# Second modulation by single-column products, gate and up rows dealt across partitions, and loads issued behind the transposes

## The edit

In the last iteration, each of the three second modulation rows becomes 16 products of a 128x128 block of `w_mod` (as the stationary operand) with one column of the activated conditioning vector, which give columns at once. Two of the three are placed ahead of the attention products of units 13 and 14, the third in unit 15. The gate row is spread over all partitions by a product of a matrix of ones with four diagonal blocks. The first two rows at the head of the kernel are computed in the same way. No row is copied by ScalarE and turned by TensorE any more.

Gate and up rows are dealt so that partition p holds rows 4p to 4p+3, which share one int32 word, one scale and one zero; one load of each serves all four blocks, and four shifts with different amounts replace one. The second norm's blocks are taken with the same stride. The loads of `w_mod` and of chunk 0 are issued whole behind the transposes of units 12 to 14 (the ones that the sync queue issues in units 11, 12 and 13), not between them. On VectorE, the dequantising of chunk 0's up weights moves behind the first two splits, and that of chunk 1's gate weights moves behind the last attention product.

```diff
+def in_blocks(ap):
+    return ap.rearrange("p (a f) -> p f a", f=KT)
...
-    s4 = place("s4", [P, 2, 2, KT, P], F16)
-    z4 = place("z4", [P, 2, 2, KT, P], F16)
+    s4 = place("s4", [P, 2, 2, P], F16)
+    z4 = place("z4", [P, 2, 2, P], F16)
...
-    q4 = place("q4", [P, 2, 2, KT, P], I32)
+    q4 = place("q4", [P, 2, 2, P], I32)
+    at[0] = wo_raw_at + G * H * 4
...
+            def load_wmod2(j, m):
+
+                sp.dma_start(wmod2[:, j, :, :], wm[:, m, :, :]).then_inc(mod_loaded[m], 16)
...
-                for k in range(KT):
-                    src = qw[m][k * ROWS:(k + 1) * ROWS, cols]
-                    sp.dma_start(q4[:, par, m, k, 0:width],
-                                 src.unsqueeze(1).to_broadcast([ROWS, PACK, width])
-                                 ).then_inc(gu_loaded[par], 16)
-                sp.dma_start(s4[:, par, m, :, 0:width],
-                             sc[m][:, cols].unsqueeze(0).to_broadcast([P, KT, width])
+                sp.dma_start(q4[:, par, m, 0:width],
+                             qw[m][:, cols].unsqueeze(1).to_broadcast([H // PACK, PACK // KT, width])
                              ).then_inc(gu_loaded[par], 16)
-                sp.dma_start(z4[:, par, m, :, 0:width],
-                             z_at[m][:, cols].unsqueeze(0).to_broadcast([P, KT, width])
+                sp.dma_start(s4[:, par, m, 0:width],
+                             sc[m][:, cols].unsqueeze(1).to_broadcast([KT, P // KT, width])
+                             ).then_inc(gu_loaded[par], 16)
+                sp.dma_start(z4[:, par, m, 0:width],
+                             z_at[m][:, cols].unsqueeze(1).to_broadcast([KT, P // KT, width])
                              ).then_inc(gu_loaded[par], 16)
 
             def unit(it, n, final):
@@ -562,17 +569,17 @@
                 if nxt < UNITS or not final:
                     for g in range(G):
                         turn(it, nxt, g)
-                        if final and NT + G - 1 <= n < NT + G + 2:
-
-                            j = n - (NT + G - 1)
-                            sp.wait_ge(proj_done, PAIRS * NF)
-                            sp.dma_start(wmod2[:, j, g, :], w_mod.rearrange("(k p) (m n) -> p m k n", p=P, m=6)
-                                         [:, (4, 3, 5)[j], g, :]).then_inc(mod_loaded[(4, 3, 5)[j]], 16)
-                        if final and n == UNITS - 2 and g % 2 == 1:
-                            sp.wait_ge(proj_done, PAIRS * NF)
-                            sp.wait_ge(wo_ready, PAIRS * 2 * G + G)
-                            sp.wait_ge(z1_stored, 3 * 16)
-                            load_gu(0, g // 2)
+                if final and n == NT + G - 1:
+                    sp.wait_ge(proj_done, PAIRS * NF)
+                    load_wmod2(0, 4)
+                    load_wmod2(1, 3)
+                if final and n == NT + G:
+                    sp.wait_ge(wo_ready, PAIRS * 2 * G + G)
+                    sp.wait_ge(z1_stored, 3 * 16)
+                    load_gu(0, 0)
+                    load_wmod2(2, 5)
+                if final and n == NT + G + 1:
+                    load_gu(0, 1)
...
-            def move_row(n, rows):
-
-                act.wait_ge(mod_row_done, n + 1)
-                nc.scalar.activation(rows[0:1, n % 2, :], ps[0:1, 4 + n % 2, :], ACT.Copy).then_inc(mod_row_moved, 1)
-
...
-                for j in range(3):
-                    act.wait_ge(row2_done, j + 1)
-                    nc.scalar.activation(mod_rows2[0:1, j, :], ps[0:1, ROW_BANKS[j], :], ACT.Copy
-                                         ).then_inc(row2_moved, 1)
-                hi_weights(0, 0)
-                hi_weights(0, 1)
                 act.wait_ge(gate_b_done, 1)
                 nc.scalar.activation(gate_b[:, :], ps[:, GATE_B_BANK, :], ACT.Copy).then_inc(gate_b_row, 1)
 
@@ -947,6 +941,7 @@
                 act.wait_ge(cols2_step, 2)
                 second_norm(0)
                 second_norm(1)
+                hi_weights(0, 0)
 
             def unit(it, n, final):
                 hd, i = n // NT, n % NT
@@ -978,6 +973,7 @@
             for n in range(UNITS):
                 unit(PAIRS - 1, n, True)
 
+            hi_weights(0, 1)
             second_norm(2)
             second_norm(3)
...
+                dve.tensor_scalar(gu_shifts[:, 0:1], shifts[:, 0:1], 4, 2, ALU.bitwise_and, ALU.logical_shift_left
+                                  ).then_inc(shifts_ready, 1)
+                dve.wait_ge(shifts_ready, 1)
+                for f in range(1, KT):
+                    dve.tensor_scalar(gu_shifts[:, f:f + 1], gu_shifts[:, 0:1], 4 * f, None, ALU.bitwise_or
+                                      ).then_inc(shifts_ready, 1)
...
+            def dequantise_gu(c, m):
+
+                par, width, n = c % 2, width_of(c), 2 * c + m
+                of = lambda ap: ap[:, 0:KT * width].rearrange("p (f n) -> p f n", f=KT)
+                all_blocks = lambda ap: ap[:, par, m, 0:width].unsqueeze(1).to_broadcast([P, KT, width])
+                dve.wait_ge(gu_loaded[par], (c // 2 + 1) * 16 * 2 * 3)
+                if n == 0:
+                    dve.wait_ge(shifts_ready, KT)
 
                 dve.wait_ge(wf_ready, n + 4)
-                if buffer_free is not None:
-                    dve.wait_ge(wf_split, buffer_free)
-                dve.tensor_scalar(of(nib[0:rows, 0:size]), q, shifts[0:rows, 0:1], 15, ALU.logical_shift_right,
+                if c > 0:
+                    dve.wait_ge(wf_split, n - 1)
+                for f in range(KT):
+                    ins = dve.tensor_scalar(of(nib)[:, f, :], q4[:, par, m, 0:width], gu_shifts[:, f:f + 1], 15,
+                                            ALU.logical_shift_right, ALU.bitwise_and)
+                ins.then_inc(dq_step, 1)
+                dve.wait_ge(dq_step, 2 * n + 1)
+                dve.tensor_tensor(of(dif), of(nib), all_blocks(z4), ALU.subtract).then_inc(dq_step, 1)
+                dve.wait_ge(dq_step, 2 * n + 2)
+                dve.tensor_tensor(of(wf[:, m, :]), of(dif), all_blocks(s4), ALU.mult).then_inc(wf_ready, 1)
...
             def second_columns():
-                dve.wait_ge(cols2_done, 1)
+                dve.wait_ge(cols2_done, 2)
                 dve.tensor_scalar(mod_cols[:, 2, :], ps[:, COLS2_BANK, 0:KT], 1.0, None, ALU.add
                                   ).then_inc(cols2_step, 1)
                 dve.tensor_copy(mod_cols[:, 3, :], ps[:, COLS2_BANK, KT:2 * KT]).then_inc(cols2_step, 1)
+
+            def gate_diagonal():
+
+                dve.wait_ge(gate_col_done, 1)
+                dve.tensor_tensor(gate_diag[:, :, :], ident[:, :].unsqueeze(1).to_broadcast([P, KT, P]),
+                                  ps[:, GATE_B_BANK, 2 * KT:3 * KT].unsqueeze(2).to_broadcast([P, KT, P]),
+                                  ALU.mult).then_inc(gate_diag_ready, 1)
 
             def unit(it, n, final):
                 hd, i = n // NT, n % NT
@@ -1363,17 +1376,18 @@
                         add_product(it, n, final)
                 else:
                     out_lo(it, n - 1)
+                    second_columns()
+                    gate_diagonal()
                     dequantise_gu(0, 0)
-                    dequantise_gu(0, 1)
                     add_product(it, n - 1, final)
-                    second_columns()
                     split_rows(1, 0, ln_f2)
                     split_rows(1, 1, ln_f2)
-                    dequantise_gu(1, 0)
+                    dequantise_gu(0, 1)
                     out_lo(it, n)
                     split_rows(1, 2, ln_f2)
                     split_rows(1, 3, ln_f2)
                     add_product(it, n, final)
+                    dequantise_gu(1, 0)
                     dequantise_gu(1, 1)
 
             for it in range(PAIRS - 1):
@@ -1436,19 +1450,21 @@
                     ins = pe.matmul(out_ap, l_lo, r_hi, start=False, stop=(n == len(terms) - 1))
                 return ins
 
+            def modulation_column(j, blocks, w, bank):
+
+                for f in range(KT):
+                    for k in range(KT):
+                        ins = pe.matmul(ps[:, bank, j * KT + f:j * KT + f + 1], blocks(w[:, j, k, :])[:, f, :],
+                                        silu_c[:, k:k + 1], start=(k == 0), stop=(k == KT - 1))
+                return ins
+
+            def in_order(ap):
+                return ap.rearrange("p (f n) -> p f n", f=KT)
+
             def modulation_columns():
-
                 for j, m in enumerate((1, 0)):
                     pe.wait_ge(mod_loaded[m], 16)
-                    for k in range(KT):
-                        ins = pe.matmul(ps[0:1, 4 + j, :], silu_c[:, k:k + 1], wmod[:, j, k, :],
-                                        start=(k == 0), stop=(k == KT - 1))
-                    ins.then_inc(mod_row_done, 1)
-                for j in range(2):
-                    pe.wait_ge(mod_row_moved, j + 1)
-                    for f in range(KT):
```

(83 more changed lines are left out.)

## What the kernel has to compute

```python
mod = (_silu(L0_c) @ L0_wmod).reshape(L0_c.shape[0], 6, 1, -1)
sa, ca, ga, sb, cb, gb = (mod[:, 0], mod[:, 1], mod[:, 2], mod[:, 3], mod[:, 4], mod[:, 5])
ga = (2 * (ga >= 0) - 1) * jnp.maximum(jnp.abs(ga), 0.25)
gb = (2 * (gb >= 0) - 1) * jnp.maximum(jnp.abs(gb), 0.25)
h = _layernorm(x, axis=-1) * (1 + ca) + sa
x = x + ga * _L0_attn_ref(h, L0_attn_w_qkv, L0_attn_w_o)
h = _layernorm(x, axis=-1) * (1 + cb) + sb
x = x + gb * _L0_ffn_ref(h, ...)
...
# one gate, up or down weight: 8 rows in one int32, scale and zero shared by 128 rows
q = qweight[k // PACK, :] >> (k % PACK * 4)[:, None] & 15
z = zeros[:, n // PACK] >> (n % PACK * 4)[None, :] & 15
zp = (z.astype(jnp.float32) + 1.0) * s
g = k // groupsize
return q.astype(jnp.float32) * s[g] - zp[g]
...
inter = gate * jax.nn.sigmoid(gate) * up
out = (inter @ Wd).astype(jnp.float16)
```

## The kernel as it stood

| what | value |
|---|---|
| time, median of 3 runs | 1102.57 us (1101.28 to 1104.44) |
| the profiled execution: its time, its span | 1100.18 us, 1098.4 us |
| TensorE busy | 1069.6 us (97%) |
| VectorE busy | 768.3 us (70%) |
| ScalarE busy | 576.0 us (52%) |
| GpSimd busy | 478.1 us (44%) |
| TensorE's share of the chain that ended last | 88% |

### Its profile

The page is one execution under the profiler, slowest core; times in us unless marked ns, Lnnn a source line. Parts: engine busy times, 40 slices in busy tenths (PEclk is TensorE's granted clock), DMA queues, the critical chain, the costliest instruction groups (busy, mean ns, idle before and its releaser), DMA issues.

```text
span 1098.4 us, 15592 instructions
## 1 busy us (share of the span) xinstructions
PE 1069.6 (97%) x5078; PEld 813.2 (74%) x5078; DVE 768.3 (70%) x1753; ACT 576.0 (52%) x1090; POOL 478.1 (44%) x452
## 2 busy tenths in 40 slices
PE   6899999999999999999999999999999989999998
PEld 3687777777887777778877776887777447888786
DVE  6578768784777588668767775777588746767545
ACT  3256657663766476556655664665476623333212
POOL 2372525452524365343435552525352445555321
PEclk9999999999999999999999999999999989999999
DMA  7246655874756476727573875466549852333131
GB/s 262 80 92 148 132 122 105 164 138 88 147 108 139 103 156 133 146 58 147 121 165 72 169 132 110 95 141 136 100 86 185 180 129 63 97 89 94 57 113 77
DMA packets 397153, 134.05 MB, mean 122 GB/s; under 512 B 332210, under 2 KB 386354, under 8 KB 397074
## 3 DMA queue, kind: packets, MB, share of 16 engines
q1 hardware_dynamic: 394914, 129.27, 55.2%
q10 hardware_dynamic: 2160, 3.79, 1.0%
HBM read 55.38 MB, written 2.13 MB: 52 GB/s over the span
## 4 chain that ended last, share of the span: by engine, by line
PE 88%; DVE 4%; DMA 2%; SPq 2%; POOL 1%; ACT 1%; issue 1%; ACTq 0%; DVEq 0%
PE ps L1434 17%; PE ps L1436 17%; PE ps L1435 17%; PE ps L1571 5%; PE ps L1572 5%; PE ps L1573 5%; PE ps L1584 5%; PE ps L1585 5%; PE ps L1586 5%; PE ps L1688 2%; PE ps L1689 2%; PE ps L1690 2%; DMA pt_even<-p 1%; SPq L507 1%; DVE p L1222 1%
## 5 line engine op out<-in xcount | busy, mean ns | idle before, releaser
L859 ACT ACTIVATE rows<-rows,low 128x128 f32<-128x128 f32 (+7 forms) x256 | 196.2, 767 | 99.0 <-DVE low L1201 98.6
L1201 DVE CUSTOM_DVE_ANT_0 rows<-ps,sdist,consts 128x128 f32<-128x128 f32 (+7 forms) x256 | 204.4, 815 | 57.3 <-PE ps L1436 54.4
L1222 DVE SCALAR_TENSOR_TENSOR p<-rows,inv_up,p 128x128 f16<-128x128 f32 (+5 forms) x192 | 178.3, 930 | 19.1 <-ACT p L876 16.7
L876 ACT ACTIVATE p<-rows,inv_up 128x128 f16<-128x128 f32 (+5 forms) x192 | 148.1, 771 | 55.3 <-DVE inv_up L1215 54.4
L690 POOL TENSOR_SCALAR rows<-rows,inv_up 128x128 f32<-128x128 f32 (+3 forms) x64 | 52.4, 818 | 275.8 <-DVE inv_up L1215 275.8
L1434 PE MATMUL ps<-k_hi,q_hi 128*128 128x512 f32 (+4 forms) x384 | 141.5, 369 | 4.0 <-DVE k_lo L1183 2.9
L1434 PE MATMUL ps<-h_hi,w_hi 128*128 128x512 f32 x320 | 129.7, 405 | 4.0 <-DVE h_lo L1091 4.0
L1436 PE MATMUL ps<-k_hi,q_lo 128*128 128x512 f32 (+4 forms) x384 | 131.4, 342 | 0.0
L1435 PE MATMUL ps<-k_lo,q_hi 128*128 128x512 f32 (+4 forms) x384 | 131.3, 342 | 0.0
L1435 PE MATMUL ps<-h_lo,w_hi 128*128 128x512 f32 x320 | 127.1, 397 | 0.0
L1436 PE MATMUL ps<-h_hi,w_lo 128*128 128x512 f32 x320 | 127.0, 397 | 0.0
(11 more groups left out here) (165 smaller groups left out, 2290.2 us busy)
## 6 DMA issues: line engine op xcount, KB each, us to landing
w_raw<-w_qkv_dram SPq DMA_DIRECT2D x72, 256.0 KB, 3.4
wo_raw<-w_o_dram SPq DMA_DIRECT2D x8, 1024.0 KB, 5.8
wmod<-w_mod_dram ACTq DMA_DIRECT2D x3, 1024.0 KB, 7.6
wmod<-w_mod_dram SPq DMA_DIRECT2D x12, 256.0 KB, 3.6
q<-gate_q_dram SPq DMA_DIRECT2D x40, 64.0 KB, 2.4
z<-z SPq DMA_DIRECT2D x20, 128.0 KB, 4.8
q<-up_q_dram SPq DMA_DIRECT2D x40, 64.0 KB, 3.7
qd<-down_q_dram SPq DMA_DIRECT2D x10, 256.0 KB, 3.4
```

What stands on the lines that cost most here:

```text
L859: nc.scalar.activation(e, e, ACT.Exp, scale=-1.0, bias=low[:, i % 2, g:g + 1], accum_out=rowsum[:, i % 2, g:g + 1]).then_inc(exp_done, 1)
L876: ins = nc.scalar.activation(pair_of(h, 0, w), row_of(h, w), ACT.Copy, scale=inv_up[:, i % 2, g:g + 1])
L1201: dve.tensor_tensor_reduce(out=halves(row_of(h, w), nb), in0=ps[:, bank:bank + nb, 0:wb], in1=halves(sdist[:, S - w:S], nb), scale=consts[ ...
L1222: dve.scalar_tensor_tensor(out=pair_of(h, w, 2 * w), in0=row_of(h, w), scalar=inv_up[:, i % 2, g:g + 1], in1=pair_of(h, 0, w), op0=ALU.mul ...
```

## A guess before measuring

TensorE carries 88% of the chain, but VectorE's wait for chunk 0's weights delays the second gate and up product. Tail 14.7 - 5.7 - 2 = 7 us, head some 0.5 us: 1095.0 us, range 1089.5 to 1100.5.

## Measured

Slower: a run takes 0.97% more time than it did.

| kernel | median, us | ratio to the kernel before, 95% interval |
|---|---|---|
| before | 1102.59 | |
| changed | 1112.78 (1111.49 to 1117.14) | 1.0097 [1.0085, 1.0109] |

The change makes the kernel 10.2 us slower. The profiled execution took 1113.89 us with a span of 1112.1 us (before: 1100.18 and 1098.4), 13.7 us more span.

What follows compares the result with a forecast made beforehand.

Steps and rivals of the forecast that it cites:

- VectorE's idle time of 13.89 us: VectorE's wait until chunk 0's weights land at 890.4 us, making everything behind late; forecast: weights there in time.
- Sixteen products cost 2 us, at 0.064 us a record: Price of one single-column modulation set on TensorE: two records a product, at the small turns' step; two sets precede unit 15.
- Unit 14's set fits into its wait for transposes: On TensorE, the modulation set ahead of unit 14's attention was to fit into that unit's wait for transposes.
- The transposes of unit 15 decide when its attention runs: Last probabilities ready at 875.7 us, about 6 us from issue to landing, so attention from about 882.5 to 888.
- The clock was charged to one idle stretch only, at 2 us: In the tail, TensorE idles during GpSimd's longer chain; the lower clock was priced at 2 us.
- The last output product of attention ends near 892.5 us: End of attention on TensorE, forecast near 892.5 us rather than 907.2, which is 14.7 us earlier.
- Some 5.7 us are given back through GpSimd's chain: Between last moments and last low weights, chunk 1's gate weights and their split add about 5.7 us to 5.4 us.
- The head gains 0.5 us: At the kernel's start, shorter products gain some 0.5 us, since VectorE's statistics take over.
- The case forecast for being slower, 1106 us: Products at 0.3 us and whole loads delay units 13 and 14: attention 8 us later, head and clock lose 3; slower 0.06.
- The feed-forward part stays bound by TensorE: The feed-forward part was to remain bound by TensorE; no size was given.

Runs made afterwards that it cites:

- the three edits together: The changed kernel with neighbouring columns in the second modulation, the activations' last low part first on GpSimd, and first modulation as rows again; 1100.60 us, ratio 0.9984.

## Looking back

### Why the prediction was wrong

The forecast was 1095.0 us, 7.6 us faster; measured were 1112.78 us, 10.2 us slower. The main cause of the outcome is the price of the single-column products on TensorE. A set of 16 of them (32 records, one modulation row) was put at 2 us and took 7.2 us, on the chain that ends last, in each of units 13 and 14, the last but two and the last but one of attention. About half of that is the layout: the stationary operands are every fourth float32 column, and with neighbouring columns in their place a set took 3.5 us and the kernel 1107.1 us, 5.7 us less by the medians. The second cause is an order on GpSimd: with the last low part of the activations put ahead of chunk 1's gate weights the kernel took 1108.6 us, 4.2 us less by the medians. With both, and the first modulation as rows again at the head, it took 1100.6 us; with the second modulation's loads in pieces as well, 1098.1 us. These 14.7 us are more than the measured loss, for 32 bytes of shift in SBUF alone make the kernel before 4.4 us faster, at 1097.3 us, and the changed kernel's tensors lie shifted by the same 32 bytes.

Point by point:

- **VectorE's idle time of 13.89 us goes: right.** Chunk 0's weights are there early and VectorE waits for no load of them. It did not bring the end forward, since everything before it had become later.
- **Sixteen products cost 2 us, at 0.064 us a record: the step that failed.** That figure was the step of small turns (transposes by TensorE) whose stationary operand has one row. The column form with 128 rows was not in the trace, but a nearer row was: 16 turns of 128x128 float32 blocks took 1.75 us, 0.109 us a record. The three sets took 7.23, 7.24 and 3.46 us in the chain of waits, 0.226 us a record with a step of 16 bytes and 0.108 to 0.113 with neighbouring columns. Two sets were 5.2 us dearer each than forecast, ahead of unit 15.
- **Unit 14's set fits into its wait for transposes: wrong.** That wait was 2.0 us, the set 7.2. Unit 13 had no wait to fill.
- **The transposes of unit 15 decide when its attention runs: wrong.** TensorE came to those products at 900.85 us and did not wait for a transpose; the chain of waits from 853.5 us to there is all but wholly TensorE's own work, with the three sets and the products slowed behind them in it.
- **The clock was charged to one idle stretch only, at 2 us.** For that stretch the size was near: behind the wait ahead of the first gate and up product twelve steps took 0.43 us instead of 0.23, 2.4 us in all. But the granted clock was at 0.50 (1.2 GHz) behind each of the three sets, too. The first nine of the 18 attention products of unit 13 stepped by 0.43 us instead of 0.22, 1.9 us more for that unit alone; in unit 14 the kernel before had such a stretch as well, behind its wait of 2.0 us.
- **The last output product of attention ends near 892.5 us: wrong.** It ended at about 910.8, 18 us later. The last probabilities alone were ready 11.3 us later than before, which the first set (7.4 us), the lower clock behind it (1.9) and a lag of 2.3 us ahead of it make up, by rows that sum to 11.6.
- **Some 5.7 us are given back through GpSimd's chain, for the second gate and up product: the mechanism was right, its place was not.** From the last moments to the last low weights it took 11.7 instead of 5.5 us, 6.2 more. But already the first gate and up product waits, for the last low part of the first half's activations, which stands behind chunk 1's gate weights in GpSimd's list. The wait was 8.78 us; the other order of the two leaves 4.33.
- **The head gains 0.5 us: wrong in sign.** The 32 products there took 13.47 us, nearly all of it at a granted clock of 0.50, where rows and turns took 8.1; the first output product of attention came 4.6 us later. With rows there again the time was 1111.8 us, 1.0 less with intervals that overlap, and the span of its trace 2.7 us shorter. Every trace with columns at the head has this product at least 2.4 us later than any with rows; how much of the loss at the end is the head's stays open within these figures.
- **The case forecast for being slower, 1106 us, named two of the right things, too small.** It put 0.3 us on a product and a delay on the whole loads. A product is two records, 0.45 us here. With the other three losses undone the whole loads cost 2.5 us by the medians: cut into pieces again they took the kernel from 1100.6 to 1098.1.
- **The feed-forward part stays bound by TensorE: right.** From its first product to the end it took 192.5 us, before 191.4.

With neighbouring columns in place of every fourth one, the same set took 3.63 us instead of 7.40. The Trainium skill, page "SBUF — State Buffer", section "Door 1: The DMA port swizzle", says that SBUF has lines of 16 bytes and that "each access that crosses to a new line pays a penalty"; with a step of four float32 elements every access does. The halving agrees with this sentence of the Trainium skill, but the passage also counts four float32 elements as the distance for which a stride is free, and here that step was not free, so the measurement decides. The doubling shows at a granted clock of 1.00 only: at 0.50 neighbouring columns took 0.21 us a record, the step 0.23.

What stays open: with the four losses undone the kernel (1098.1 us) is no faster than the kernel before with 32 bytes of shift (1097.3 us). So something still uses up what VectorE's earlier start gives. In the trace stand three sets of about 3.6 us, a lower clock behind them and a wait of 4.33 us; that these are the whole of it is argued, and how it divides was not tried. Nor is 1098.1 us yet the time of a finished kernel, for with neighbouring columns the second norm takes two modulation rows in the other order.

### What to carry to other kernels

Price a product from a row with the same stationary operand, its rows, its type and its step in memory, not from one that only has the same few moving columns: here the row that was taken was wrong by a factor of 3.5. Turns of blocks of the same size and type, 0.109 us a record, would have given the price without the step; what the step adds no row of the trace showed. When work moves later on one engine, follow it through every engine that keeps its list in order, to the first step that stands behind it, here three engines on. And before a layout change is judged by its purpose, shift the old layout by the same bytes: 32 bytes were worth 4.4 us, nearly half of the measured loss.

### What the runs showed of the hardware

- At a granted clock of 1.00 a step of 16 bytes between the float32 elements of the stationary doubles a single-column product's price (0.113 to 0.226 us a record). With the step the price is the same at 0.50; with neighbouring columns it is 0.21 us there (64 records in 13.47 us), so at 0.50 the step costs little. For the turns of the second norm, which take the same step, TensorE's weight load by the trace grows from a median of 141 to 210 ns, but 16 of them take 1.92 us in the chain of waits, with neighbouring columns 1.75. Why the products pay so much more than the turns was not tried.
- In the changed kernel the granted clock fell to 0.50 in or behind every set of single-column products, although TensorE counts as busy all through it. This does not happen each time: with rows at the head, and with the three edits together, it stayed at 1.00 behind the third set.
- 32 bytes of shift in SBUF changed the pace of products that were not touched: the three products of the projections stepped by 0.233 to 0.235 us in the kernel before and by 0.231 with the shift (mean distance between the starts of neighbouring records in the timeline from 100 to 800 us, at a granted clock of 1.00). Which of the shifted tensors does it was not tried.
